# A recommendation tower on one core: ten tables looked up by one-hot matmuls instead of twelve, 64 gathers, and one subtraction for both tables of a unit

### What does this kernel compute?

```python
e = jnp.stack([tbl_0[ids[:, 0]], tbl_1[ids[:, 1]], ..., tbl_25[ids[:, 25]]], axis=1)
combined = jnp.concatenate([dense_features[:, None, :], e], axis=1)      # 512 x 27 x 128
interactions = jnp.einsum('bfd,bgd->bfg', combined, combined)
iu, ju = jnp.triu_indices(27, k=1)
z = interactions[:, iu, ju]
h = jnp.concatenate([z, r_dense_features], axis=1)                       # 512 x 479
h = jnp.maximum(h @ W_top1 + b_top1, 0.0)                                # 479 x 512
h = jnp.maximum(h @ W_top2 + b_top2, 0.0)                                # 512 x 256
y = h @ W_top3                                                           # 256 x 1
```

### Which lines change?

Tables 24 and 25 leave the list of tables that are looked up. There are now 10 looked-up tables in 10 units and 16 gathered tables, so 64 gathers and 17 turns: four of four tables for each tile, the last of them split into two of two. In a unit VectorE now makes all its one-hots first, and then subtracts the high parts of both tables in one instruction of 1,024 columns instead of two of 512 that stood among the one-hots; the semaphore `low_set` counts units instead of tables. Seven turns instead of six stand between the units, and VectorE's `turned_out(6)` moves ahead of `pairs_out(0)`; on VectorE `turned_out(16)` now stands ahead of `relu2(2)`. `first_ids_i` now shares the memory of `y_sb`.

```diff
--- before.py
+++ after.py
@@ -15,7 +15,7 @@
 
 
 
-MATMUL_TABLES = [1, 8, 14, 17, 18, 19, 20, 21, 22, 23, 24, 25]
+MATMUL_TABLES = [1, 8, 14, 17, 18, 19, 20, 21, 22, 23]
 LOOKUPS = len(MATMUL_TABLES)
 GATHER_TABLES = [f for f in range(TABLES) if f not in MATMUL_TABLES]
 GATHERS = len(GATHER_TABLES)
@@ -30,7 +30,7 @@
 UNITS = 2 * PAIRS
 
 
-DVE_CHUNKS = [4, 3, 4, 3, 4, 3, 4, 3, 4, 3, 4, 3]
+DVE_CHUNKS = [4, 3, 4, 3, 4, 3, 4, 3, 4, 3]
 DVE_BEFORE = [sum(DVE_CHUNKS[:u]) for u in range(UNITS + 1)]
 ACT_BEFORE = [HALF_CHUNKS * u - DVE_BEFORE[u] for u in range(UNITS + 1)]
 RING = 4
@@ -55,9 +55,10 @@
               + [f + 1 for f in GATHER_TABLES[GROUP:]])
 
 
-TURNS = [(0, 0, 4), (0, 4, 8), (0, 8, 12), (0, 12, 14), (1, 0, 4), (1, 4, 8), (1, 8, 12), (1, 12, 14), (2, 0, 4), (2, 4, 8), (2, 8, 12), (2, 12, 14), (3, 0, 4), (3, 4, 8), (3, 8, 12), (3, 12, 14)]
+TURNS = [(t, first, first + GROUP) for t in range(TILES) for first in range(0, GATHERS, GROUP)]
+TURNS[-1:] = [(TILES - 1, GATHERS - GROUP, GATHERS - 2), (TILES - 1, GATHERS - 2, GATHERS)]
 TURNS_UP_TO = [sum(1 for turn in TURNS if turn[0] <= t) for t in range(TILES)]
-TURNED_BEHIND = [[], [], [0], [1], [], [2], [3], [], [4], [], [], [5]]
+TURNED_BEHIND = [[], [], [0], [1], [2], [3], [4], [5], [], [6]]
 
 
 WARM_UPS = [2, 3, 10]
@@ -112,7 +113,6 @@
         one = sb("one", [P, 1])
         scratch = sb("scratch", [P, 1])
         distance = sb("distance", [P, SIDE, BATCH])
-        first_ids_i = sb("first_ids_i", [SPREAD, BATCH], i32)
         first_ids = sb("first_ids", [SPREAD, BATCH], fp32r)
         pick = sb("pick", [SPREAD, SPREAD], fp32r)
         ids_sb = [sb(f"ids_sb{n}", [P, SIDE, BATCH]) for n in range(IDS_RING)]
@@ -127,7 +127,8 @@
         b2_sb = sb("b2_sb", [P, CHUNKS2])
         hid1 = sb("hid1", [P, CHUNKS1, P])
         hid2 = sb("hid2", [P, CHUNKS2, P])
-        y_sb = sb("y_sb", [1, BATCH])
+        y_sb = sb("y_sb", [SPREAD, BATCH])
+        first_ids_i = y_sb.bitcast(i32)
 
         turn_ps = [ps(f"turn_ps{n}", [P, GROUP, P]) for n in range(2)]
         gram_ps = ps("gram_ps", [P, LANE, STEP])
@@ -200,9 +201,9 @@
             for u in range(UNITS):
                 m, h = u // 2, u % 2
                 if u >= RING:
-                    sp.wait_ge(low_set, SIDE * (u - RING + 1))
+                    sp.wait_ge(low_set, u - RING + 1)
                 if h == 0 and m >= IDS_RING:
-                    sp.wait_ge(low_set, SIDE * (2 * (m - IDS_RING) + 2))
+                    sp.wait_ge(low_set, 2 * (m - IDS_RING) + 2)
                     sp.wait_ge(onehot_set_s, ACT_BEFORE[2 * (m - IDS_RING) + 2])
                 if h == 0 and m >= 1:
                     sp.dma_start(ids_sb[m % IDS_RING].bitcast(i32)[:, :, :],
@@ -222,7 +223,7 @@
             sp.dma_start(b2_sb[:, :], b2).then_inc(small_in, 16)
             sp.dma_start(w2_sb[:, :, :], w2).then_inc(w2_in, 16)
             sp.wait_ge(y_out, TILES)
-            sp.dma_start(out, y_sb[:, :]).then_inc(stored, 16)
+            sp.dma_start(out, y_sb[0:1, :]).then_inc(stored, 16)
             sp.wait_ge(stored, 16)
 
         @block.gpsimd
@@ -255,7 +256,7 @@
                     pe.wait_ge(lookup_out, n - 1)
                 pe.wait_ge(high_set, SIDE * u + b + 1)
                 if part == 1:
-                    pe.wait_ge(low_set, SIDE * u + b + 1)
+                    pe.wait_ge(low_set, u + 1)
                 for c in range(HALF_CHUNKS):
                     if part == 0 and b == 0 and c < DVE_CHUNKS[u]:
                         pe.wait_ge(onehot_set_v, DVE_BEFORE[u] + c + 1)
@@ -402,9 +403,8 @@
                     turn(k)
             gram(0)
             look_up_rest(LOOKUPS - 2)
-            turn(6)
+            turn(7)
             look_up_rest(LOOKUPS - 1)
-            turn(7)
             for s in range(SLOTS + 1):
                 pe.wait_ge(w1_in[s], 16)
             pe.wait_ge(w2_in, 16)
@@ -440,6 +440,7 @@
             for k in range(CHUNKS1):
                 layer2(2, k)
             turn(15)
+            turn(16)
             layer3(2)
             gram(3)
 
@@ -514,14 +515,13 @@
                     dve.wait_ge(first_half_done, m)
                 elif m >= 1:
                     dve.wait_ge(lookup_done, SIDE * m)
-                for b in range(SIDE):
-                    for c in (range(2), range(2, DVE_CHUNKS[u]))[b]:
-                        nc.vector.tensor_scalar(onehot[u % 2][:, c, :, 0:samples(SIDE * m)], ids_of(u, 0, samples(SIDE * m)),
-                                                row_id[:, h * HALF_CHUNKS + c:h * HALF_CHUNKS + c + 1],
-                                                None, ALU.is_equal).then_inc(onehot_set_v, 1)
-                    dve.wait_ge(high_set, SIDE * u + b + 1)
-                    nc.vector.tensor_tensor(parts[u % 2][:, 1, b, :], table_sb[u % RING][:, b, :],
-                                            parts[u % 2][:, 0, b, :].bitcast(fp32), ALU.subtract).then_inc(low_set, 1)
+                for c in range(DVE_CHUNKS[u]):
+                    nc.vector.tensor_scalar(onehot[u % 2][:, c, :, 0:samples(SIDE * m)], ids_of(u, 0, samples(SIDE * m)),
+                                            row_id[:, h * HALF_CHUNKS + c:h * HALF_CHUNKS + c + 1],
+                                            None, ALU.is_equal).then_inc(onehot_set_v, 1)
+                dve.wait_ge(high_set, SIDE * (u + 1))
+                nc.vector.tensor_tensor(parts[u % 2][:, 1, :, :], table_sb[u % RING][:, :, :],
+                                        parts[u % 2][:, 0, :, :].bitcast(fp32), ALU.subtract).then_inc(low_set, 1)
                 for k in TURNED_BEHIND[u - 2] if u >= 2 else []:
                     if k % 2 == 0:
                         turned_out(k)
@@ -564,8 +564,8 @@
             rest_onehot(UNITS - 2)
             rest_onehot(UNITS - 1)
             repeat(1)
+            turned_out(6)
             pairs_out(0)
-            turned_out(6)
             first_turned_out(8)
             pairs_out(1)
             relu2(0)
@@ -574,6 +574,7 @@
             relu2(1)
             first_turned_out(12)
             turned_out(14)
+            turned_out(16)
             relu2(2)
             pairs_out(3)
 
@@ -636,7 +637,7 @@
                 for k in TURNED_BEHIND[u - 2] if u >= 2 else []:
                     if k % 2 == 1:
                         turned_out(k)
-                if u == 9:
+                if u == UNITS - 3:
                     act.wait_ge(dense_in, 16)
                     for slot in (DENSE_SLOT, AGAIN + DENSE_SLOT):
                         last = nc.scalar.copy(feat[:, :, slot, :], dense_rows[:, :].rearrange("p (m j) -> p m j", j=BLOCK))
@@ -665,7 +666,7 @@
 
             def result_out(t):
                 act.wait_ge(y_done, t + 1)
-                nc.scalar.copy(y_sb[:, bass.ts(t, P)], y_ps).then_inc(y_out, 1)
+                nc.scalar.copy(y_sb[0:1, bass.ts(t, P)], y_ps).then_inc(y_out, 1)
 
             def last_result_out(t):
                 for c in range(CHUNKS2):
@@ -673,7 +674,7 @@
                     nc.scalar.activation(hid2[:, c, :].rearrange("p (a b) -> p a b", b=STEP), last_hid2_ps[c], ACT.Relu,
                                          bias=b2_sb[:, c:c + 1]).then_inc(hid2_out, 1)
                 act.wait_ge(y_done, t + 1)
-                nc.scalar.copy(y_sb[:, bass.ts(t, P)].rearrange("p (a b) -> p a b", b=STEP), last_y_ps).then_inc(y_out, 1)
+                nc.scalar.copy(y_sb[0:1, bass.ts(t, P)].rearrange("p (a b) -> p a b", b=STEP), last_y_ps).then_inc(y_out, 1)
 
             pairs_of(0, 2)
             rest_result(LOOKUPS - 2)
```

### What does the profiler show before the change?

The page is one execution under the profiler, slowest core; times in us unless marked ns, Lnnn a source line. Parts: engine busy times, 40 slices in busy tenths (PEclk is TensorE's granted clock), DMA queues, the critical chain, the costliest instruction groups (busy, mean ns, idle before and its releaser), DMA issues.

```text
span 114.3 us, 2683 instructions
## 1 busy us (share of the span) xinstructions
PE 105.9 (93%) x1064; PEld 92.4 (81%) x1064; DVE 73.4 (64%) x162; ACT 63.7 (56%) x149; POOL 57.6 (50%) x63
## 2 busy tenths in 40 slices
PE   4979999999999998997999999989998998995992
PEld 3637788888888886887999999969997996994990
DVE  3599599999898997989459614960099213059000
ACT  5583339659769589494159414863088431058222
POOL 2777777777776877777777777660000000000000
PEclk9999999999999999999999999999999999999999
DMA  2999997998968992378121121120000000000000
GB/s 79 283 282 381 371 356 224 312 318 266 300 149 296 324 318 64 77 211 228 49 67 46 46 72 49 46 60 14 6 0 0 0 6 0 0 6 0 0 0 1
DMA packets 7713, 15.17 MB, mean 133 GB/s; under 512 B 2067, under 2 KB 2067, under 8 KB 7702
## 3 DMA queue, kind: packets, MB, share of 16 engines
q1 hardware_dynamic: 5766, 11.29, 29.9%
q0 software_dynamic: 1792, 3.67, 11.8%
q10 hardware_dynamic: 144, 0.05, 0.2%
HBM read 15.00 MB, written 0.00 MB: 131 GB/s over the span
## 4 chain that ended last, share of the span: by engine, by line
PE 72%; DVE 15%; ACT 7%; issue 3%; POOL 1%; DVEq 0%; POOLq 0%
PE gram_ps L264 32%; PE gram_ps L322 14%; DVE pairs L475 12%; PE hid_ps L334 8%; PE hid_ps L290 4%; PE turn_ps L302 3%; ACT parts L601 2%; PE hid_ps L329 2%; PE turn_ps L334 2%; ACT onehot L618 2%; PE hid_ps L356 2%; PE hid_ps L366 2%; DVE hid L544 1%; ACT distance L615 1%; DVE onehot L519 1%
## 5 line engine op out<-in xcount | busy, mean ns | idle before, releaser
L240 POOL DMA_INDIRECT rows<-tbl,index x56 | 56.8, 1014 | 18.0 <-issue 16.8
L264 PE MATMUL gram_ps<-onehot,parts 128*128 128x512 f32 (+1 forms) x192 | 45.7, 394 | 1.6 <-ACT onehot L618 0.7
L264 PEld LDWEIGHTS gram_ps<-onehot,parts 128*128 128x128 f32 x192 | 35.1, 196 | 10.3 <-DVE onehot L519 2.0
L519 DVE TENSOR_SCALAR onehot<-ids_sb,row_id 128x1024 fp32r<-128x1024 int32 (+2 forms) x42 | 28.6, 717 | 2.6 <-PE gram_ps L264 1.8
L475 DVE COPY pairs<-gram_ps 32x128 f32<-32x128 f32 (+1 forms) x64 | 18.1, 282 | 19.0 <-PE gram_ps L322 18.0
L475 ACT COPY pairs<-gram_ps 32x128 f32<-32x128 f32 (+1 forms) x64 | 16.5, 258 | 15.6 <-PE gram_ps L322 14.6
L523 DVE TENSOR_TENSOR parts<-table_sb,parts 128x512 fp32r<-128x512 f32 x24 | 16.3, 680 | 1.1 <-ACT parts L601 1.1
L322 PEld LDWEIGHTS gram_ps<-feat 128*64 128x64 f32 x512 | 15.7, 138 | 0.9 <-issue 0.6
L322 PE MATMUL gram_ps<-feat 128*64 128x54 f32 x512 | 16.2, 222 | 0.2 <-issue 0.2
L601 ACT CAST parts<-table_sb 128x512 fp32r<-128x512 f32 x24 | 13.8, 619 | 4.3 <-PE gram_ps L264 3.8
L334 PE MATMUL hid_ps<-pairs,w_sb 128*128 128x128 f32 x112 | 14.7, 276 | 0.1
(11 more groups left out here) (43 smaller groups left out, 57.1 us busy)
## 6 DMA issues: line engine op xcount, KB each, us to landing
table_sb<-padded SPq DMA_DIRECT2D x24, 256.0 KB, 4.9
ids_sb<-ids_rows SPq DMA_DIRECT2D x5, 512.0 KB, 4.4
w_sb<-w SPq DMA_DIRECT2D x5, 256.0 KB, 3.3
rows<-tbl,index POOLq DMA_INDIRECT x56, 3.9
w_sb<-w SPq DMA_DIRECT2D x1, 512.0 KB, 5.0
dense_rows<-dense_t SPq DMA_DIRECT2D x1, 256.0 KB, 5.9
dense_sb<-dense_pair_columns SPq DMA_DIRECT2D x1, 256.0 KB, 5.4
index<-ids ACTq DMA_DIRECT2D x1, 52.0 KB, 1.8
```

Of the source, the lines that this page charges most:

```text
L240: pool.indirect_dma_start(rows[:, t, n, :], None, tables[f], bass.IndirectOffsetOnAxis(ap=index[:, t, f:f + 1], axis=0),).then_inc(gathere ...
L264: last = nc.tensor.matmul(lookup_bank(n), parts[u % 2][:, part, b, c * DIM:(c + 1) * DIM], onehot[u % 2][:, c, b, 0:samples(n)].rearrange( ...
L519: nc.vector.tensor_scalar(onehot[u % 2][:, c, :, 0:samples(SIDE * m)], ids_of(u, 0, samples(SIDE * m)), row_id[:, h * HALF_CHUNKS + c:h * ...
```

### How long did it take before?

| | before |
|---|---|
| time, median of 3 runs | 117.07 us (117.0 to 117.4) |
| profiled execution, its own time | 116.45 us |
| its span in the profile | 114.3 us |
| TensorE matmul busy | 105.9 us, 93% |
| VectorE busy | 73.4 us, 64% |
| ScalarE busy | 63.7 us, 56% |
| GpSimd busy | 57.6 us, 50% |
| granted TensorE clock | 1.0 |

### What was expected?

The prediction took TensorE to bound the kernel where the change acts. Its terms, -7.3 + 0.9 - 0.6 + 0.3 + 0.4, sum to -6.3 us, or 110.8 us, with a range of 109.6 to 112.2 us.

### What happened to the run time?

Faster: a run takes 5.7% less time than it did.

| | before | after |
|---|---|---|
| time, median | 117.03 us | 110.33 us |
| ratio of the times | | 0.943, 95% interval 0.938 to 0.948 |
| profiled execution, its own time | 116.45 us | 110.32 us |
| its span | 114.3 us | 108.5 us |

The kernel became 5.7% faster. One of the four executions after took 112.29 us at a mean granted clock of 0.985, and the ratio leaves it out.

What follows compares the result with a forecast made beforehand.

Steps and rivals of the forecast that it cites:

- The main cause: Lookups before the first gram: TensorE, 93% busy, loses two full units of 16 matmuls at 3.67 us each, -7.3 us.
- The first unit: Third one-hot no longer behind a 0.68 us subtraction; TensorE, which waited until 7.67 us, goes on some 0.6 us earlier.
- Later units and ScalarE: Later units: low part comes out later and two ScalarE turn copies stand ahead of its one-hots; 0.3 us charged.
- general sum: TensorE's work overall: two full units go, -7.3 us; eight more gathered blocks cost two turns' worth, +0.9 us.
- Ahead of the last gram: VectorE's relu waits for one more copy of two blocks, about 0.4 us.
- The gathers: Before the last gram: at 1.32 us pitch the 64th lands at 88.4 to 89.9 us; just fits or costs up to 0.7.

### Why was the prediction right, and which terms were off?

The forecast was 110.8 us and the kernel took 110.33 us, 6.7 us less than before. Point by point:

**The main cause.** The prediction held that TensorE's own time bounds the lookups and that two full units of 16 matmuls (3.67 us each) go: -7.3 us, with 0.9 us of new transposes. That is what happened. From the first turn to the first gram the traces show 33.76 us before and 27.25 after, -6.51; with six of the eight new transposed blocks in that stretch (0.66 us) and 0.3 us charged for later waits the forecast comes to -6.4. The run that settles the cause put 7.66 us of matmuls whose results nobody reads into two of the remaining units, and no other work (one execution, 116.59 us): from the first turn to the first gram 7.08 us came back, against the 7.17 (6.51 and the 0.66 of new transposes) that the change had taken there, and to the end of the span 6.94, while the 1 MB of loads, the one-hots and the roundings stayed away. That leaves no share that can be seen for saved DMA traffic or saved VectorE time. With the new tables and VectorE's old order the kernel took 110.46 us, nearly the whole gain; its stretch from the first turn to the first gram was 27.27 us, the same within 0.02.

**The first unit, -0.6 us forecast.** The mechanism was right: the third matmul no longer waits behind a subtraction (it started at 7.67 us before and at 7.04 after). The size was off in the two traces, where the first turn came only 0.39 us earlier. The matmuls of the first 12 us start 0.43 us apart (the 1.2 GHz level), those behind 0.23 us apart (2.4 GHz), and the change came at about 12 us in both. A lead of 0.63 us at the slow pitch is 1.5 matmuls, worth 0.34 us at the fast one. What the order is worth over many executions stays open. With ten tables it was 0.4 us (means of 110.32 and 110.71 us, the second uncertain by some 0.4). In the kernel of twelve tables the order alone brought 115.34 us instead of 116.89, of which some 1.1 us lie inside the span. The pitch changed at 11.9 to 14.0 us in three traces with the old order and at 10.4 to 12.2 in five with the new one, so the earlier start may also bring the faster clock forward; the ranges overlap, and that is not shown.

**Later units and ScalarE, +0.3 us forecast.** The size held: TensorE's idle times ahead of the last one-hots of the last unit, 0.17 and 0.39 us before, became one of 0.93 us. The cause is not separated: it was 0.91 us with the new tables and VectorE's old order, and 0.83 with the new order alone in the kernel of twelve tables, whose stretch to the first gram did not grow (33.79 us against 33.76).

**Behind the first gram.** Two transposed blocks fewer stand between the first and the second gram, and the forecast's general sum counted them as 0.2 us won there. The stretch stayed at 11.75 us (11.76 after): ScalarE's copies of the pair products, on the chain after the change, now end last there, where before it was TensorE's own work. Between the second and the third gram the 0.23 us more are two transposed blocks more.

**Ahead of the last gram, +0.4 us forecast.** This term was too small. The stretch from the second last to the last gram grew by 0.85 us. The prediction charged one copy that now stands ahead of the relu, and 0.22 us of transposes in the general sum; it missed that this copy also ties the relu to both turns, which before ran beside it. The relu moved ahead of the copy brought 0.8 us back (87.56 instead of 88.35 us from the first turn to the end), with the wait between layer 2 and the last gram at 1.35 us, as before the change.

**The gathers, 0 to +0.7 us forecast.** The estimate was that the 64th starts near 86.0 and lands at 88.4 to 89.9, a narrow fit. It started at 86.7, and TensorE waited 0.16 us for it in the first trace and 0.99 us in another, where TensorE was early. In that second trace the granted clock fell to 0.50 from 93 to 95 us, after TensorE had been busy for only 0.98 us between 89 and 92, and the kernel took 112.70 us. Four of ten executions of the changed kernel show such a clock (a mean of 0.984 or 0.985) and took 111.33 to 113.18 us; whether the wait brings it was not tested. That the start fell near 86.0 is partly luck. The estimate took the pitch of before (1.32 us) as given; with VectorE's old order 64 gathers ran at 1.30, and the merged subtraction slowed them to 1.33 to 1.34. With VectorE's old order the 64th started at 84.4 and 84.8 us, 2 to 3 us earlier; with only the order changed in the kernel of 56 gathers the last started at 79.2 instead of 75.4. The gathers that start 0.54 us into the subtraction of 1.21 us take 1.49 us and more instead of 0.94 to 1.02; there are four or five of them among the 64 of a trace. The Trainium skill, "SBUF — State Buffer", section "SBUF: two separate sides", describes a port pair that VectorE and GpSimd take as an exclusive lock, for a VectorE instruction with two inputs in SBUF when the GpSimd one reads SBUF too; the longer gathers fit it. A subtraction that starts while a gather runs (31.38 us, the gather from 30.59 to 31.61) takes its usual 1.21 us and shows no lock in the other direction, and this case has no run that tests the lock by itself.

**The sum.** The traces give -5.8 us of span, the forecast was -6.3 and the medians say -6.7. Of what lies between -5.8 and -6.7, 0.35 us is time outside the span (2.1 to 2.2 us before, 1.75 to 1.9 us in all other kernels; not explained by any run). The rest is that the profiled execution before (116.45 us) was 0.58 us below the median, and among the quicker of 22 that range from 116.04 to 117.57. What differs so much between two traces of one kernel is the moment at which the matmul pitch changes: 13.2 and 14.0 us with the new tables and VectorE's old order, with the first turn 0.39 us apart, so 0.45 us per us. That the forecast lay within 0.5 us owes something to errors of opposite sign: the forecast took the first unit, the stretch behind the first gram and the tail each for 0.2 us better than the two traces show, and left out the 0.35 us outside the span and a kernel before that is mostly slower than its profiled execution.

### What carries over to other kernels?

Price a unit of work by the stretch in which it is the bottleneck, and check it by putting only that engine's time back: here 7.66 us of matmuls without a use restored 6.94 us, and no saved load or VectorE work is needed to explain the gain. When a merged instruction on VectorE saves a fixed cost, look at what GpSimd issues meanwhile: the new order won 0.4 us or somewhat more in the first unit, and the merge took 2 to 3 us of slack from the gathers, which now sit at the edge of the chain: when TensorE is early it waits for them, 0.99 us in one trace. And when work is added near the end, look at each engine's order there: one copy ahead of a relu that TensorE waits for cost 0.8 us, and behind it nothing.

### What did the runs show of the hardware that was not expected?

TensorE's first lookups run at half rate although its granted clock reads 1.00 in the profile: 512-column matmuls start 0.43 us apart and later 0.23 us apart. How many start before the change differs from trace to trace: 11 before, 14 and 16 with the new tables and VectorE's old order, 12 with the new order alone, and 9, 10, 13 and 13 in four traces whose kernels (the changed one twice, the one with the extra matmuls, the one with the relu first) have the same program up to that moment. By the Trainium skill, "TensorE: Matmul & The Clock Gate", section "The HAM clock gate", the count of slow matmuls varies from run to run of one kernel; these four traces agree. The moments lie 3.6 us apart in all, which at 0.45 us per us is an estimated 1.6 us at the end; the 22 executions of the kernel before lie within 1.5 us. So a difference of 0.4 us between two kernels has to be read from a stretch of the trace behind the change, or from many executions.

Gathers by GpSimd and a VectorE subtraction with both inputs in SBUF are not independent: a gather that starts 0.54 us into a subtraction of 1,024 columns (at 31.92 us, the subtraction at 31.38) takes 1.50 us, and its neighbour 1.02. Gathers that start as far into a subtraction of 512 columns (0.68 us) take 0.95 to 1.10 us.
